# Second attention's preparation: parts of keys and rows on GpSimd, row products behind the high parts alone, own rows split ahead of half the weights

## The chip, the cores and the metric

The program runs on the 8 cores of one Trainium2 chip. Each core computes its own share of the output and nothing is exchanged between cores, so the time of a run is that of its slowest core, in device microseconds (us). TensorE (PE) multiplies matrices and writes to PSUM, ScalarE (ACT) and VectorE (DVE) read PSUM and SBUF, GpSimd (POOL) works on SBUF alone, SyncE (SP) issues DMAs. Each engine runs its instructions in order; between engines only semaphores order the work.

## What is computed

A transformer of two layers on 2048 tokens of width 128, each layer an attention and a mixture of experts, with a layer norm after each. The change lies in the second attention:

```python
def _L1_attn_ref(x, wq, wk, wv, wo):          # x: 1 x 2048 x 128; 16 heads of 64
    q, k, v = (proj(wq), proj(wk), proj(wv))  # proj: x @ w.T, split into heads
    scores = jnp.einsum('bhqd,bhkd->bhqk', q, k) * scale
    scores = jnp.where(causal, scores, -jnp.inf)
    probs = jax.nn.softmax(scores, axis=-1)
    out = jnp.einsum('bhqk,bhkd->bhqd', probs, v)
    return jnp.einsum('bse,he->bsh', out, wo)
...
x = _layernorm(x + _L1_attn_ref(x, L1_attn_wq, L1_attn_wk, L1_attn_wv, L1_attn_wo), axis=-1)
```

## The kernel before

Ahead of the second attention all cores do the same work on all tokens; from here on each core keeps 16 rows of every 128 as its own queries, 256 in all, and attends to all 2048 keys. For each head the product of the two weights, Wq Wk (`wqk`), is made at the end of the layer before and lies in PSUM banks 4 to 7. So a score is (own row) x `wqk` x (row), and the keys are the rows themselves, transposed (`xT`).

Products are kept exact to about float32 by splitting each operand in two: a high part (a copy into the type fp32r, which rounds) and a low part (the operand less its high part). `product` (L864 to L866) adds three matmuls: high x high, low x high, high x low. Every operand of a product therefore takes a copy and a subtraction.

The function `layer1_attention` has a preparation and a loop. The preparation, in order:

1. PE selects the own rows out of `x` (L1578), ACT copies them (`spread`, L1684), PE transposes them (L1583), which leaves the own rows' transpose in PSUM bank 1.
2. ACT makes `wqk_hi` in four pieces (L1687), DVE `wqk_lo` (L1727). ACT copies the transposed own rows to `xT_own` (L1689) and to `own_hi` (L1691); DVE makes `own_lo` from the two in SBUF (L1730). PE transposes `xT_own` back (L1587), which ACT stores as `x_own` (L1696), the rows that are added to the result at the end.
3. ACT makes `x_hi` (L1694) and DVE `x_lo` (L1733), four pieces each, from `xT`; `x_lo` lies over `xT`.
4. PE makes `qk` = own rows x `wqk` for eight pairs of heads, into banks 0 to 7 (48 matmuls of 128x256 on L864 to L866). ACT turns each bank into `qk_hi` (L1699), DVE into `qk_lo` (L1736). Between them ACT makes `rows_hi` (L1703) and DVE `rows_lo` (L1741) from `x`, four pieces each; `rows_lo` lies over `x`.
5. PE waits for all eight `qk_lo` and all four `x_lo` (L1603, L1604) and starts the loop.

The loop follows a list of steps that `layer1_steps` writes: "rows" is one matmul of high parts only (L1610), with a mask on the diagonal (L1612), from which DVE takes a row maximum (L1748); "peak" gathers the maxima of a block (L1753); "shift" has PE turn them (L1622) and DVE write them into row 0 of `qk_hi` (L1758), so that each score comes out less its maximum; "scores" is a `product` of keys and `qk` (L864 to L866), of which ACT makes exponentials twice, as `p_hi` (L1711) and `probs` (L1712), and POOL the low part `p_lo` (L1570); "sums" multiplies them with `rows` (L1650 to L1653); "denominator" and "mix" divide. The list begins with four "rows", one "peak", one "shift", and then the first "scores". POOL has nothing to do in the preparation but two memsets (L1562, L1564).

Of the kernel before, what the change touches and what calls it, by code (L numbers as in the profile page):

```python
# [12 lines left out]
F32 = mybir.dt.float32  # L13
# [5 lines left out]
ALU = mybir.AluOpType  # L19
ACT = mybir.ActivationFunctionType  # L20
# [1464 lines left out]
def layer1_attention(chip, weights, later, own):  # L1485
# [6 lines left out]
    with ExitStack() as ctx:  # L1492
# [30 lines left out]
        s_load, s_const = weights.s_load, sem("const")  # L1523
        s_xhi, s_xlo, s_own, s_own_sb, s_row, s_row_sb = sem("xhi"), sem("xlo"), sem("own"), sem("own_sb"), sem("row"), sem("row_sb")
# [4 lines left out]
        s_heads, s_heads_sb, s_out, s_y = sem("heads"), sem("heads_sb"), sem("out"), sem("y")  # L1529
        ROW_BANKS, SCORE_BANK, SCORE_BANKS, MIX_BANK, DEN_BANK = 2, 2, 3, 5, 7  # L1530
# [22 lines left out]
        with nc.Block() as block:  # L1553
# [6 lines left out]
            @block.gpsimd  # L1560
            def _(pool):
                nc.gpsimd.memset(row_max[:, :, :], -3.0e38).then_inc(s_const, 1)  # L1562
                pool.wait_ge(s_own, 1)
                nc.gpsimd.memset(chip.x[:, :, 0:1], 1.0).then_inc(s_ones, 1)  # L1564
                for u in range(len(UNITS1)):
# [116 lines left out]
            def _(act):  # L1682
                act.wait_ge(s_own, 1)
                nc.scalar.activation(spread[:, :, :].rearrange("p b e -> p (b e)"), ps[:, 0, :], ACT.Copy).then_inc(s_own_sb, 1)  # L1684
                for n in range(H1 // TB):
                    act.wait_ge(s_wqk, n + 1)
                    nc.scalar.activation(wqk_hi[:, weights.heads_of(n), :], ps[:, WQK_BANK + n, :].rearrange("p (h e) -> p h e", e=E), ACT.Copy).then_inc(s_whi, 1)  # L1687
                act.wait_ge(s_own, 2)
                nc.scalar.activation(chip.xT_own.rearrange("p (t j) -> p t j", j=OWN), ps[:, 1, :].rearrange("p (t j) -> p t j", j=Q0)[:, :, 0:OWN],  # L1689
                                     ACT.Copy).then_inc(s_own_sb, 1)  # L1690
                nc.scalar.activation(own_hi.rearrange("p (t j) -> p t j", j=OWN), ps[:, 1, :].rearrange("p (t j) -> p t j", j=Q0)[:, :, 0:OWN],  # L1691
                                     ACT.Copy).then_inc(s_own_sb, 1)
                for c in range(NC):
                    nc.scalar.activation(x_hi[:, chunk(c)], chip.xT[:, chunk(c)], ACT.Copy).then_inc(s_xhi, 1)  # L1694
                act.wait_ge(s_row, 1)
                nc.scalar.activation(chip.x_own[:, :, :].rearrange("p t e -> p (t e)"), ps[:, 2, 0:TQ * E], ACT.Copy).then_inc(s_row_sb, 1)  # L1696
                for n in range(PAIRS1):
                    act.wait_ge(s_qk, n + 1)
                    nc.scalar.activation(qk_hi[:, :, heads_of(n), :], ps[:, n, :].rearrange("p (h t j) -> p t h j", h=2, t=T), ACT.Copy).then_inc(s_hi, 1)  # L1699
                    if n < NC:  # L1700
                        if n == 0:
                            act.wait_ge(s_ones, 1)
                        nc.scalar.activation(rows_hi[:, n * TB:(n + 1) * TB, :], chip.x[:, n * TB:(n + 1) * TB, :], ACT.Copy).then_inc(s_rhi, 1)  # L1703
# [17 lines left out]
            def _(dve):  # L1721
# [3 lines left out]
                for n in range(H1 // TB):  # L1725
# [3 lines left out]
                dve.wait_ge(s_own_sb, 3)  # L1729
                nc.vector.tensor_tensor(own_lo[:, :], chip.xT_own[:, :], own_hi[:, :].bitcast(F32), ALU.subtract).then_inc(s_own_sb, 1)  # L1730
                for c in range(NC):
                    dve.wait_ge(s_xhi, c + 1)
                    nc.vector.tensor_tensor(x_lo[:, chunk(c)], chip.xT[:, chunk(c)], x_hi[:, chunk(c)].bitcast(F32), ALU.subtract).then_inc(s_xlo, 1)  # L1733
                for n in range(PAIRS1):
# [3 lines left out]
                    if n % 2:  # L1738
                        tiles = slice(n // 2 * TB, (n // 2 + 1) * TB)
                        dve.wait_ge(s_rhi, n // 2 + 1)  # L1740
                        nc.vector.tensor_tensor(rows_lo[:, tiles, :], chip.x[:, tiles, :], rows_hi[:, tiles, :].bitcast(F32), ALU.subtract).then_inc(s_rlo, 1)  # L1741
# [288 lines left out]
```

## Time and profile before

| | us |
|---|---|
| median of 3 runs | 738.04 (734.55 to 741.98) |
| the profiled execution | 733.5 |
| its slowest core, first to last instruction | 731.3 (core 3) |
| PE busy in it | 594.5 (81%) |
| DVE, ACT, POOL busy in it | 433.3, 381.9, 287.6 |

The last line of interest is the difference of 2.2 us between the time and the span, which lies around the instructions. Times in rows count from the span's start on the core that is named; without a name it is core 3. In a timeline each row has the start, the duration, the engine, the line, the operation, what it writes and reads, and in brackets how long its engine had been idle before it and which instruction ended that. The ends of matmuls are modelled. The granted clock is a share of 2.4 GHz: 1.00 is 2.4 GHz, 0.50 is 1.2 GHz.

### The profile page before, as it was taken

The numbers are of one execution on the slowest core, as the hardware profiler recorded it, in microseconds if no ns is written. First come the engines' busy times: TensorE is split into PE (matmuls) and PEld (weight loads), VectorE is DVE, ScalarE is ACT, GpSimd is POOL, SyncE is SP. The second block draws the span as 40 slices with busy tenths as digits, with TensorE's granted clock in tenths as the row PEclk, the third lists the DMA queues.
The fourth block names the chain that finished last, engine by engine and source line by source line (L and its number), as shares of the span: only waits on it lengthen the run. The fifth ranks groups of instructions, "written<-read, shape, count | busy, mean of one in ns | idle before, by whom it ended". The sixth has DMA issues, their size and how long they took to land. (4 is left out here: it accounts for less than half of the span.)

```text
span 731.3 us, 11189 instructions; the slowest of 8 cores (722.9 to 731.3 us)
## 1 busy us (share of the span) xinstructions
PE 594.5 (81%) x3488; PEld 432.0 (59%) x3488; DVE 433.3 (59%) x1288; ACT 381.9 (52%) x831; POOL 287.6 (39%) x325
## 2 busy tenths in 40 slices
PE   4695999999999987615987888926689899999796
PEld 1463656656566654514876776815456676677585
DVE  5069766966889963586453343466678764522334
ACT  2644478657856568572433343337334455574642
POOL 6000222322334348204564555400144576684351
PEclk9869899999999999756999899955798999999898
DMA  3202000200020340321111112142900000000000
GB/s 100 57 2 57 1 1 1 60 1 2 1 58 2 112 145 1 103 72 26 37 45 34 37 40 36 35 115 67 336 1 1 1 0 1 0 1 2 0 1 8
DMA packets 20075, 29.23 MB, mean 40 GB/s; under 512 B 2386, under 2 KB 14164, under 8 KB 19252
## 3 DMA queue, kind: packets, MB, share of 16 engines
q1 hardware_dynamic: 17524, 23.41, 11.2%
q0 software_dynamic: 2496, 5.12, 2.8%
q8 instruction: 31, 0.51, 0.3%
q14 instruction: 24, 0.20, 0.1%
HBM read 20.59 MB, written 3.74 MB: 33 GB/s over the span
## 5 line engine op out<-in xcount | busy, mean ns | idle before, releaser
L659 DVE CUSTOM_DVE_ANT_0 ps<-ps,const 128x384 f32<-128x384 f32 (+1 forms) x256 | 133.7, 565 | 32.0 <-PE ps L500 31.2
L608 ACT ACTIVATE a_probs<-ps 128x384 f32<-128x384 f32 (+1 forms) x256 | 110.2, 484 | 67.3 <-PE ps L518 66.4
L1570 POOL TENSOR_TENSOR a_p_lo<-a_probs,a_p_hi 128x512 fp32r<-128x512 f32 x72 | 88.7, 1236 | 73.0 <-ACT a_probs L1712 71.7
L518 PE MATMUL ps<-a_q_st,a_k_own 128*128 128x384 f32 (+1 forms) x256 | 93.2, 385 | 5.1 <-DVE a_row_max L659 5.0
L500 PE MATMUL ps<-a_k_own,a_q_st 128*128 128x384 f32 (+1 forms) x256 | 88.6, 368 | 9.7 <-DMA a_k_own<-a_k_st 4.9
L439 POOL TENSOR_SCALAR_AFFINE_SELECT a_probs<-a_probs 128x512 f32<-128x512 f32 x60 | 40.1, 669 | 128.1 <-ACT a_probs L608 128.1
L1711 ACT ACTIVATE a_p_hi<-ps 128x512 fp32r<-128x512 f32 x72 | 41.4, 574 | 75.4 <-PE ps L866 51.2
L518 PEld LDWEIGHTS ps<-a_q_st,a_k_own 128*128 128x128 f32 x256 | 47.6, 191 | 38.5 <-ACT a_probs L608 25.8
L443 POOL TENSOR_SCALAR_AFFINE_SELECT a_probs<-a_probs 128x512 f32<-128x512 f32 x60 | 38.7, 644 | 70.2 <-ACT a_probs L608 70.2
L1748 DVE TENSOR_REDUCE a_row_max<-ps 128x1 f32<-128x512 f32 (+3 forms) x80 | 47.9, 607 | 28.8 <-PE ps L1610 17.4
L500 PEld LDWEIGHTS ps<-a_k_own,a_q_st 128*128 128x128 f32 x256 | 48.8, 195 | 23.5 <-ACT a_vT L578 7.6
L1257 DVE TENSOR_TENSOR f_hT_lo<-ps,f_hT_hi 128x512 fp32r<-128x512 f32 x39 | 26.9, 691 | 57.7 <-ACT f_hT_hi L1133 43.0
L1127 ACT ACTIVATE f_hid<-ps 128x512 f32<-128x512 f32 x39 | 23.4, 599 | 72.3 <-PE ps L1028 41.1
L962 POOL DMA_INDIRECT z_rows<-f_out,f_target x39 | 38.6, 989 | 54.8 <-DVE f_out L1267 48.4
L534 PE MATMUL ps<-a_probs,a_v_pv 128*32 128x256 f32 (+2 forms) x704 | 53.0, 397 | 6.1 <-POOL a_probs L443 3.3
L950 POOL DMA_INDIRECT f_x_in<-x_rows,f_source x39 | 38.7, 991 | 37.0 <-DVE f_owner L1243 26.8
L1712 ACT ACTIVATE a_probs<-ps 128x512 f32<-128x512 f32 x72 | 41.0, 569 | 0.0
L1610 PE MATMUL ps<-a_x_hi,a_qk_hi 128*128 128x512 f32 (+3 forms) x80 | 32.8, 421 | 7.7 <-DVE a_row_max L1748 5.1
L659 DVE DVE_READ_ACCUMULATOR2_ANT a_row_max<- 128x1 f32 x256 | 36.3, 142 | 0.0
L1046 PE MATMUL ps<-f_w,f_hT_hi 128*128 x156 | 29.3, 312 | 6.9 <-ACT f_hT_hi L1133 6.9
L1773 DVE RECIPROCAL a_rec<-ps 128x512 f32<-128x512 f32 x8 | 26.9, 3358 | 7.3 <-PE ps L1660 7.3
L1650 PE MATMUL ps<-a_p_hi,a_rows_hi 128*128 128x512 f32 x72 | 30.2, 419 | 0.0
(307 smaller groups left out, 1375.7 us busy)
## 6 DMA issues: line engine op xcount, KB each, us to landing
f_w<-in_ffn SPq DMA_DIRECT2D x2, 3328.0 KB, 22.0
a_k_own<-a_k_st SPq DMA_DIRECT2D x16, 256.0 KB, 4.3
f_raw<-in_w SPq DMA_DIRECT2D x2, 2048.0 KB, 12.5
f_rows<-z_rows SPq DMA_DIRECT2D x8, 256.0 KB, 5.7
x<-in_x SPq DMA_DIRECT2D x4, 256.0 KB, 6.4
x_rows<-x SPq DMA_DIRECT2D x2, 512.0 KB, 3.9
f_x_in<-x_rows,f_source POOLq DMA_INDIRECT x39
z_rows<-f_out,f_target POOLq DMA_INDIRECT x39
```

Source lines behind the costliest of these rows:

```text
L439: nc.gpsimd.affine_select(out=pr[:, :, 0:P], in_=pr[:, :, 0:P], compare_op=ALU.is_gt, fill=0.0, base=0, pattern=[[0, G0], [1, P]], channel ...
L443: nc.gpsimd.affine_select(out=pr[:, :, 2 * P:], in_=pr[:, :, 2 * P:], compare_op=ALU.is_ge, fill=0.0, base=0, pattern=[[0, G0], [-1, P]], ...
L500: nc.tensor.matmul(bank[:, 0:(hi_t - lo + 1) * P], q_st[:, g % QB0, t * P:(t + 1) * P], k_own[:, b, a, lo * P:(hi_t + 1) * P], start=True, ...
L518: nc.tensor.matmul(ps[:, score_bank(u), (lo - kb + 1) * P:(hi_t - kb + 2) * P], k_own[:, b, a, kb * P:(kb + 1) * P], q_st[:, g % QB0, lo * ...
L534: last = nc.tensor.matmul(ps[quadrant(a), OUT_BANK + o % 2, u % TB * P:(v % TB + 1) * P], v_pv[:, b, kb, a, :], probs[:, (g * T + kb) % PB ...
L608: nc.scalar.activation(probs[:, (g * T + kb) % PB0, a, cols], ps[:, score_bank(u), cols], ACT.Exp, scale=SCALE0).then_inc(s_exp, 1)
L659: nc.vector.tensor_tensor_reduce(out=sc, in0=sc, in1=chip.const[:, CONST_MASK + (lo - t + 1) * P:CONST_MASK + (hi_t - t + 2) * P], scale=1 ...
L950: nc.gpsimd.indirect_dma_start(out=x_in[:, n % NG, :], out_offset=None, in_=x_rows[:, :], in_offset=bass.IndirectOffsetOnAxis(ap=source[:, ...
L1570: nc.gpsimd.tensor_tensor(p_lo[:, u % NLOW, lo:], probs[:, u % NRAW, lo:], p_hi[:, u % NPB, lo:].bitcast(F32), ALU.subtract).then_inc(s_p_ ...
L1711: nc.scalar.activation(p_hi[:, u % NPB, lo:], ps[:, SCORE_BANK + u % SCORE_BANKS, lo:], ACT.Exp, scale=SCALE1)
L1712: nc.scalar.activation(probs[:, u % NRAW, lo:], ps[:, SCORE_BANK + u % SCORE_BANKS, lo:], ACT.Exp, scale=SCALE1).then_inc(s_exp, 1)
L1748: nc.vector.reduce_max(row_max[:, t * HALVES1 + half, piece:piece + 1], ps[:, n % ROW_BANKS, 0:width], AX.X).then_inc(s_max, 1)
```

## The change

Six edits, all in the preparation. (a) `x_lo`, `rows_hi` and `rows_lo` are made by POOL, twelve instructions ahead of its first `p_lo`. (b) ACT makes `own_hi` after two of the four `wqk_hi`, DVE `own_lo` after two of the four `wqk_lo`, and straight from PSUM bank 1; `xT_own` is copied later, under a semaphore of its own. (c) PE starts the first `qk` products when half of `wqk_lo` is there, and waits for the rest ahead of the fifth. (d) The transposes back to `x_own` come behind the last product, in bank 4. (e) The loop's first "rows" waits for `qk_hi` alone. (f) The wait for all `qk_lo` stands at the first "shift", those for `x_lo` and for the copy of `x_own` (bank 4 is a bank of scores) at the first "scores".

```diff
 (POOL)
                 nc.gpsimd.memset(chip.x[:, :, 0:1], 1.0).then_inc(s_ones, 1)
+                for c in range(NC):
+                    pool.wait_ge(s_xhi, c + 1)
+                    nc.gpsimd.tensor_tensor(x_lo[:, chunk(c)], chip.xT[:, chunk(c)], x_hi[:, chunk(c)].bitcast(F32), ALU.subtract).then_inc(s_xlo, 1)
+                pool.wait_ge(s_ones, 1)
+                for c in range(NC):
+                    nc.gpsimd.tensor_copy(rows_hi[:, c * TB:(c + 1) * TB, :], chip.x[:, c * TB:(c + 1) * TB, :]).then_inc(s_rhi, 1)
+                for c in range(NC):
+                    pool.wait_ge(s_rhi, c + 1)
+                    nc.gpsimd.tensor_tensor(rows_lo[...], chip.x[...], rows_hi[...].bitcast(F32), ALU.subtract).then_inc(s_rlo, 1)
 (PE)
-                pe.wait_ge(s_own_sb, 2)
-                for b in range(TQ):
-                    last = nc.tensor.transpose(ps[:, 2, tile(b)], chip.xT_own[:, tile(b)], chip.ident)
-                last.then_inc(s_row, 1)
-                pe.wait_ge(s_own_sb, 4)
-                pe.wait_ge(s_wlo, H1 // TB)
+                pe.wait_ge(s_own_sb, 3)
+                pe.wait_ge(s_wlo, H1 // TB // 2)
                 for n in range(PAIRS1):
-                    if n == 2:
-                        pe.wait_ge(s_row_sb, 1)
+                    if n == 1:
+                        pe.wait_ge(s_own_xT, 1)
+                    if n == PAIRS1 // 2:
+                        pe.wait_ge(s_wlo, H1 // TB)
...
+                    if n == PAIRS1 - 1:
+                        pe.wait_ge(s_lo, OWN_BANK + 1)
+                        for b in range(TQ):
+                            last = nc.tensor.transpose(ps[:, OWN_BANK, tile(b)], chip.xT_own[:, tile(b)], chip.ident)
+                        last.then_inc(s_row, 1)
-                pe.wait_ge(s_lo, PAIRS1)
-                pe.wait_ge(s_xlo, NC)
+                pe.wait_ge(s_hi, PAIRS1)
                 pe.wait_ge(s_const, 4)
...
                     elif what == "shift":
                         pe.wait_ge(s_neg, n + 1)
+                        if n == 0:
+                            pe.wait_ge(s_lo, PAIRS1)
...
                     elif what == "scores":
+                        if n == 0:
+                            pe.wait_ge(s_xlo, NC)
+                            pe.wait_ge(s_row_sb, 1)
 (DVE)
-                dve.wait_ge(s_own_sb, 3)
-                nc.vector.tensor_tensor(own_lo[:, :], chip.xT_own[:, :], own_hi[:, :].bitcast(F32), ALU.subtract).then_inc(s_own_sb, 1)
...
+                wqk_low(0)
+                wqk_low(1)
+                dve.wait_ge(s_own_sb, 2)
+                nc.vector.tensor_tensor(own_lo.rearrange(...), ps[:, 1, :].rearrange(...)[:, :, 0:OWN], own_hi..., ALU.subtract).then_inc(s_own_sb, 1)
+                wqk_low(2)
+                wqk_low(3)
```

How this moves the instructions is seen on two engines. On DVE, between the parts of `wqk` and the first row maximum (`a_` stands ahead of the names of this attention; `y` and `x` are the tensors that hold own rows and rows), there stood before:

```order
L1727 TENSOR_TENSOR a_wqk_lo<-ps,a_wqk_hi 128x4x128 [waits a1_whi] x4
L1730 TENSOR_TENSOR a_own_lo<-y,a_own_hi 128x256 [waits a1_own_sb]
L1733 TENSOR_TENSOR a_x_lo<-xT,a_x_hi 128x512 [waits a1_xhi] x4
L1736 TENSOR_TENSOR a_qk_lo<-ps,a_qk_hi 128x16x32 [waits a1_hi] x2
L1741 TENSOR_TENSOR a_rows_lo<-x,a_rows_hi 128x512 [waits a1_rhi]
...
L1748 TENSOR_REDUCE a_row_max<-ps 128x1 [waits a1_rows,a1_const]
```

and now:

```order
L1748 TENSOR_TENSOR a_wqk_lo<-ps,a_wqk_hi 128x4x128 [waits a1_whi] x2
L1754 TENSOR_TENSOR a_own_lo<-ps,a_own_hi 128x256 [waits a1_own_sb]
L1748 TENSOR_TENSOR a_wqk_lo<-ps,a_wqk_hi 128x4x128 [waits a1_whi] x2
L1760 TENSOR_TENSOR a_qk_lo<-ps,a_qk_hi 128x16x32 [waits a1_hi] x8
L1768 TENSOR_REDUCE a_row_max<-ps 128x1 [waits a1_rows,a1_const]
```

Eight subtractions have left DVE, `own_lo` stands two pieces earlier, and the eight `qk_lo` follow each other. On PE, around the first row products, there stood before:

```order
L866 MATMUL ps<-a_own_hi,a_wqk_lo 128x256
L1610 MATMUL ps<-a_x_hi,a_qk_hi 128x384 [waits a1_const,a1_xlo,a1_lo]
L1612 MATMUL ps<-a_after_q,a_ident_bf 128x128
...
L1622 MATMUL ps<-a_ident_bf,a_neg_max 1x128 [waits a1_neg]
...
L864 MATMUL ps<-a_qk_hi,a_x_hi 128x512 [waits a1_shift]
```

and now:

```order
L866 MATMUL ps<-a_own_hi,a_wqk_lo 128x256
L1610 MATMUL ps<-const,y 128x128 [waits a1_lo]
L1610 MATMUL ps<-const,y 128x128
L1624 MATMUL ps<-a_x_hi,a_qk_hi 128x384 [waits a1_const,a1_hi]
L1626 MATMUL ps<-a_after_q,a_ident_bf 128x128
...
L1638 MATMUL ps<-a_ident_bf,a_neg_max 1x128 [waits a1_lo,a1_neg]
...
L864 MATMUL ps<-a_qk_hi,a_x_hi 128x512 [waits a1_shift,a1_row_sb,a1_xlo]
```

The waits for the low parts have moved from the first row product to the shift and the first score, and the two transposes stand between the last product and the first row product.

## Rows read from the trace of the kernel before

**Rows 1.** Timeline, second half of the preparation: last low part, loop's start, first score.
```profile
507.15 0.60 ACT L1699 ACTIVATE a_qk_hi<-ps 128x512 fp32r<-128x512 f32 x1 [0.23 <-PE ps L866]
508.80 0.28 PE L864 MATMUL ps<-a_own_hi,a_wqk_hi 128*128 128x256 f32 x1
512.59 0.28 PE L866 MATMUL ps<-a_own_hi,a_wqk_lo 128*128 128x256 f32 x1
514.69 0.68 DVE L1736 TENSOR_TENSOR a_qk_lo<-ps,a_qk_hi 128x512 fp32r<-128x512 f32 x1
515.42 0.59 PE L1610 MATMUL ps<-a_x_hi,a_qk_hi 128*128 128x384 f32 x1 [2.56 <-DVE a_qk_lo L1736]
516.25 1.05 DVE L1748 TENSOR_REDUCE a_row_max<-ps 128x1 f32<-128x384 f32 x2 [0.28 <-PE ps L1612]
517.83 1.36 DVE L1748 TENSOR_REDUCE a_row_max<-ps 128x1 f32<-128x512 f32 x2 [0.53 <-PE ps L1612]
520.80 0.80 PE L864 MATMUL ps<-a_qk_hi,a_x_hi 128*128 128x512 f32 x1 [0.77 <-DVE a_qk_hi L1758]
```
**Rows 2.** Stretches: us, busy (x instructions) of PE, PEld, DVE, ACT, POOL, clock, DMA, GB/s.
```profile
512.90:515.40 2.50, 0.00 (x0) 0.00 (x0) 2.50 (x6) 1.89 (x3) 0.00 (x0) 1.00 0.94 299
515.40:521.00 5.60, 3.66 (x13) 1.98 (x14) 3.83 (x7) 0.00 (x0) 0.00 (x0) 0.51 0.97 335
521.00:531.00 10.00, 7.83 (x33) 5.55 (x34) 5.72 (x12) 3.25 (x6) 4.24 (x3) 0.76 0.87 315
551.00:600.00 49.00, 45.55 (x210) 32.78 (x209) 34.80 (x50) 23.70 (x46) 28.96 (x24) 0.98 0.00 1
```
**Rows 3.** Timeline, first half of the preparation, up to the first product.
```profile
499.49 1.93 PE L1578 MATMUL ps<-x,const 128*32 128x128 f32 x32 [1.12 <-PEq L922]
501.97 2.06 ACT L1687 ACTIVATE a_wqk_hi<-ps 128x512 fp32r<-128x512 f32 x4
502.13 1.11 PE L1583 MATMUL ps<-const,y 128*128 128x128 f32 x4 [0.71 <-ACT y L1684]
502.60 2.48 DVE L1727 TENSOR_TENSOR a_wqk_lo<-ps,a_wqk_hi 128x512 fp32r<-128x512 f32 x4 [2.54 <-ACT a_wqk_hi L1687]
504.14 0.45 ACT L1691 ACTIVATE a_own_hi<-ps 128x256 fp32r<-128x256 f32 x1
504.41 2.24 ACT L1694 ACTIVATE a_x_hi<-xT 128x512 fp32r<-128x512 f32 x4
505.00 0.42 DVE L1730 TENSOR_TENSOR a_own_lo<-y,a_own_hi 128x256 fp32r<-128x256 f32 x1
505.33 2.49 DVE L1733 TENSOR_TENSOR a_x_lo<-xT,a_x_hi 128x512 fp32r<-128x512 f32 x4
505.47 0.58 PE L864 MATMUL ps<-a_own_hi,a_wqk_hi 128*128 128x256 f32 x1 [0.41 <-DVE a_own_lo L1730]
```
**Rows 4.** POOL by line, all of the span: duration in ns min/median/max.
```profile
L233 POOL TENSOR_TENSOR f_w_lo<-f_raw,f_w_hi x8: 1267/1274/1322, 277.8 to 294.6; 128x512 fp32r<-128x512 f32 x8
L1482 POOL CAST f_owner<-f_w x2: 1570/1570/1571, 596.2 to 597.8; 128x1664 fp32r<-128x1664 f32 x2
```
**Rows 5.** Timeline of the loop: POOL's first low part, and the exponential that waits.
```profile
523.66 1.28 POOL L1570 TENSOR_TENSOR a_p_lo<-a_probs,a_p_hi 128x512 fp32r<-128x512 f32 x1 [22.03 <-ACT a_probs L1712]
528.15 0.60 ACT L1711 ACTIVATE a_p_hi<-ps 128x512 fp32r<-128x512 f32 x1 [1.40 <-PE ps L1637]
```
**Rows 6.** DMA issues: transfer, queue, count, KB, median us from issue to landing.
```profile
y<-in_wv SPq DMA_DIRECT2D x1, 512.0 KB, 7.0
```
**Rows 7.** Timeline of the loop: POOL beside two subtractions or products of DVE.
```profile
529.07 1.20 DVE L1761 TENSOR_TENSOR a_wv<-a_wv,y 128x1024 f32<-128x1024 f32 x1
529.31 2.10 POOL L1570 TENSOR_TENSOR a_p_lo<-a_probs,a_p_hi 128x512 fp32r<-128x512 f32 x1 [1.20 <-ACT a_probs L1712]
543.18 1.27 POOL L1570 TENSOR_TENSOR a_p_lo<-a_probs,a_p_hi 128x512 fp32r<-128x512 f32 x1 [1.38 <-ACT a_probs L1712]
543.90 0.69 DVE L1777 TENSOR_TENSOR a_mixed<-ps,a_rec 128x512 f32<-128x512 f32 x1
```

More of the change, by code:

```diff
@@ L1564, in _ @@
                 nc.gpsimd.memset(chip.x[:, :, 0:1], 1.0).then_inc(s_ones, 1)
+                for c in range(NC):
[6 more added lines that the diff above has]
+                    pool.wait_ge(s_rhi, c + 1)
+                    nc.gpsimd.tensor_tensor(rows_lo[:, c * TB:(c + 1) * TB, :], chip.x[:, c * TB:(c + 1) * TB, :], rows_hi[:, c * TB:(c + 1) * TB, :].bitcast(F32),
+                                            ALU.subtract).then_inc(s_rlo, 1)
                 for u in range(len(UNITS1)):
@@ L1684, in _, with wqk_high @@
                 nc.scalar.activation(spread[:, :, :].rearrange("p b e -> p (b e)"), ps[:, 0, :], ACT.Copy).then_inc(s_own_sb, 1)
-                for n in range(H1 // TB):
+                def wqk_high(n):
                     act.wait_ge(s_wqk, n + 1)
                     nc.scalar.activation(wqk_hi[:, weights.heads_of(n), :], ps[:, WQK_BANK + n, :].rearrange("p (h e) -> p h e", e=E), ACT.Copy).then_inc(s_whi, 1)
+                wqk_high(0)
+                wqk_high(1)
                 act.wait_ge(s_own, 2)
-                nc.scalar.activation(chip.xT_own.rearrange("p (t j) -> p t j", j=OWN), ps[:, 1, :].rearrange("p (t j) -> p t j", j=Q0)[:, :, 0:OWN],
-                                     ACT.Copy).then_inc(s_own_sb, 1)
                 nc.scalar.activation(own_hi.rearrange("p (t j) -> p t j", j=OWN), ps[:, 1, :].rearrange("p (t j) -> p t j", j=Q0)[:, :, 0:OWN],
                                      ACT.Copy).then_inc(s_own_sb, 1)
+                wqk_high(2)
+                wqk_high(3)
+                act.wait_ge(s_own_sb, 3)
+                nc.scalar.activation(chip.xT_own.rearrange("p (t j) -> p t j", j=OWN), ps[:, 1, :].rearrange("p (t j) -> p t j", j=Q0)[:, :, 0:OWN],
+                                     ACT.Copy).then_inc(s_own_xT, 1)
                 for c in range(NC):
                     nc.scalar.activation(x_hi[:, chunk(c)], chip.xT[:, chunk(c)], ACT.Copy).then_inc(s_xhi, 1)
-                act.wait_ge(s_row, 1)
-                nc.scalar.activation(chip.x_own[:, :, :].rearrange("p t e -> p (t e)"), ps[:, 2, 0:TQ * E], ACT.Copy).then_inc(s_row_sb, 1)
                 for n in range(PAIRS1):
@@ L1699, in _ @@
                     nc.scalar.activation(qk_hi[:, :, heads_of(n), :], ps[:, n, :].rearrange("p (h t j) -> p t h j", h=2, t=T), ACT.Copy).then_inc(s_hi, 1)
[L1700 to L1703, printed above, removed]
+                act.wait_ge(s_row, 1)
+                nc.scalar.activation(chip.x_own[:, :, :].rearrange("p t e -> p (t e)"), ps[:, OWN_BANK, 0:TQ * E], ACT.Copy).then_inc(s_row_sb, 1)
                 for u, (m, kt) in enumerate(UNITS1):
@@ L1724, in _, with wqk_low @@
                 nc.vector.tensor_copy(after_q[:, :], chip.const[:, CONST_AFTER_Q:CONST_AFTER_Q + P]).then_inc(s_const, 1)
-                for n in range(H1 // TB):
+                def wqk_low(n):
                     dve.wait_ge(s_whi, n + 1)
@@ L1728, in _ @@
                                             wqk_hi[:, weights.heads_of(n), :].bitcast(F32), ALU.subtract).then_inc(s_wlo, 1)
-                dve.wait_ge(s_own_sb, 3)
-                nc.vector.tensor_tensor(own_lo[:, :], chip.xT_own[:, :], own_hi[:, :].bitcast(F32), ALU.subtract).then_inc(s_own_sb, 1)
-                for c in range(NC):
-                    dve.wait_ge(s_xhi, c + 1)
-                    nc.vector.tensor_tensor(x_lo[:, chunk(c)], chip.xT[:, chunk(c)], x_hi[:, chunk(c)].bitcast(F32), ALU.subtract).then_inc(s_xlo, 1)
+                wqk_low(0)
+                wqk_low(1)
+                dve.wait_ge(s_own_sb, 2)
+                nc.vector.tensor_tensor(own_lo.rearrange("p (t j) -> p t j", j=OWN), ps[:, 1, :].rearrange("p (t j) -> p t j", j=Q0)[:, :, 0:OWN],
+                                        own_hi.bitcast(F32).rearrange("p (t j) -> p t j", j=OWN), ALU.subtract).then_inc(s_own_sb, 1)
+                wqk_low(2)
+                wqk_low(3)
                 for n in range(PAIRS1):
@@ L1737, in _ @@
                                             qk_hi[:, :, heads_of(n), :].bitcast(F32), ALU.subtract).then_inc(s_lo, 1)
[L1738 to L1741, printed above, removed]
                 dve.wait_ge(s_const, 4)
```

2 lines of the change are left out of this document (added).

## The prediction

> **What bounds the kernel now.** I looked first at the timeline around the start of the loop, then at the busy shares by stretch, then back along the preparation. The timeline [rows 1] shows the stall at the loop's start: the last `qk` product begins at 512.59 and ends at 512.87, and the first row product begins at 515.42, after 2.56 us in which PE had nothing; the bracket names DVE's last `qk_lo`, which began at 514.69 and took 0.68. The stretch from 512.90 to 515.40 [rows 2] shows why: DVE is busy for 2.50 of 2.50 us with six instructions, PE for 0.00, and POOL for 0.00. So DVE's queue sets the loop's start, and POOL is free. What DVE still has to do there is partly not needed by the row product: that one reads high parts only. From 515.42 on the chain is: row products, four row maxima (516.25 to 519.19), peak, shift, and the first score at 520.80. Behind it the loop hangs on PE: from 551 to 600 PE is busy for 45.55 of 49.00 us [rows 2]. So a loop that starts earlier should end earlier by as much, unless something that does not move stops it.
>
> **The first product comes 1.16 us earlier.** Now PE's first product (505.47) waits for `own_lo`, which DVE makes at 505.00 after four `wqk_lo` (2.48 us from 502.60) [rows 3]. With the change, `own_hi` needs only the transposes, which end at 502.13 + 1.11 = 503.24, and takes 0.45: ready at 503.74 with 0.05 for the signal. Two of the four `wqk_lo` end at 502.60 + 1.24 = 503.84, and `own_lo` takes 0.42: 504.26. PE followed 0.05 later before, so the first product begins at 504.31 instead of 505.47. Half of `wqk_lo` is there by then; the other half follows by 504.26 + 1.24 = 505.50, long before the fifth pair needs it. The copy of `xT_own`, which PE waits for ahead of the second pair, costs about 0.45 on ACT behind the last two `wqk_hi` and ends near 505.2, within the first pair (six matmuls of 0.22). The two transposes that left the front cost nothing there, and nothing at their new place: PE waits then for ACT's last `qk_hi` (0.60) anyway. What SP issues hangs on the transposes at 502.13, which do not move.
>
> `own_lo` now reads PSUM instead of SBUF. In the rows a subtraction of 128x512 costs the same from either: four `wqk_lo` with one operand in PSUM took 2.48, four `x_lo` with both in SBUF 2.49 [rows 3], so I leave it at 0.42. The Trainium skill (VectorE: DVE Perf Modes, section on the TRN2 errata) has a fixed cost of 120 cycles for VectorE from PSUM and 58 from SBUF, which at 0.96 GHz would be an estimated 0.06 us more here and a gain of 2.94 instead of 3.0 in the sum below; the measured rows decide.
>
> **The products end 0.62 us earlier.** The 48 products ran at two speeds [rows 1, 3]: the first 15 from 505.47 to 508.80, 0.222 apart, the last 32 from 508.80 to 512.59, 0.118 apart, so TensorE's clock went from 1.2 to 2.4 GHz at about 508.7. If it rises at the same moment, the 1.16 us buy 1.16 / 0.222 = 5.2 products at the slow rate, which are then not run at the fast one: 5.2 x 0.118 = 0.62. If the rise moves along, the gain is the whole 1.16. I take 0.62: nothing in the change makes PE busier ahead of 504.31. The last product then ends at 512.25.
>
> **The row product waits for one copy, not for DVE's queue.** ACT's last `qk_hi` starts about 0.05 after the last product and takes 0.60 [rows 1]: 512.90, and PE's first row product follows at 512.95, 0.70 after the products instead of 2.55. That is another 1.85. ACT is not late for it: `xT_own` ends near 505.2, four `x_hi` take 2.24 [rows 3], so the first `qk_hi` starts near 507.4, and eight at 0.52 (2.06 / 4) would be through by 511.6 if PE were never late. DVE has only `qk_lo` left; its last starts with 512.95 and ends at 513.63. The first row maximum came 0.83 after the row product [rows 1], at 513.78, so DVE is just free. `qk_lo` is thus no longer waited for, and neither at the shift.
>
> **The maxima run closer.** The second pair of maxima stood idle for 0.53 before 517.83, waiting for PE [rows 1], while the clock granted was 0.51; from 512.90 to 515.40 it was still 1.00 [rows 2], though PE did nothing. The row products now begin 0.70 after the products and their first three fall into that time, so I take the 0.53 as gained; at the other end it is 0.
>
> Sum: 0.62 + 1.85 + 0.53 = **3.0 us** earlier for the first score (517.8 instead of 520.80), between 2.47 (no maxima gain) and 3.54 (the clock rising with the products).
>
> **What lies beside it.** POOL gets twelve instructions. A subtraction of this size took 1.274 there [rows 4], against about 0.62 on DVE. The copy of 128x512 to `rows_hi` has no row: the cast of 128x1664 took 1.570, so 512 / 1664 of that, 0.48, is the lower end, and the two-operand 1.274 the upper; I take 0.6, near the row of the same operation. POOL starts when the first `x_hi` ends (about 505.8) and has `x_lo` at 505.8 + 4 x 1.27 = 510.9; the first score wants it at 517.8, a slack of 6.9. `rows_hi` ends at 513.3 and `rows_lo` at 518.4 (521.1 at the upper end). Its next work, the first `p_lo`, began at 523.66 after 22.03 idle [rows 5] and would now be wanted at 520.7. At the upper end it is 0.4 late; the exponential that needs that `p_lo` came at 528.15, 3.2 us after `p_lo` ended, and waited for PE, so that costs nothing either. If POOL were later by more than about 3 us, the third exponential would wait on it. The transfer of `wv` lands 7.0 us after issue [rows 6], about 510.5, and is used at 529.07 [rows 7].
>
> **The sum against the time.** The profiled execution took 733.5, span 731.3 and 2.2 around it; less 3.0 that is 730.5. It stands 4.5 below the median of the runs shown, 738.04, so I give the median: 738.04 - 3.0 = **735.0**.
>
> **Rivals.**
>
> *GpSimd and VectorE block each other (slower).* If a `qk_lo` on DVE has to wait for the POOL instruction that runs, each of the eight costs up to 0.68 + 1.28 = 1.96 instead of 0.68, as POOL is busy without a break from 505.8 to 518.4. From 507.5 they would end at 523.2, and the row maxima, behind them in DVE's queue, start 6.95 later than at 516.25; less 0.53 that is 6.4 slower: 739.9 profiled, 744.4 as a median. It decides from 0.4 us of waiting per `qk_lo`, which uses up the 3.0. For it: a `p_lo` that ran beside DVE's `a_wv` took 2.10 instead of 1.27 [rows 7]. Against it: `a_wv` reads two tensors of SBUF; `a_mixed`, which like `qk_lo` reads one of PSUM and one of SBUF, took 0.69 beside a `p_lo` of 1.27, both unstretched. The Trainium skill (SBUF — State Buffer, section Summary: rules for kernel authors) has the one that starts second blocked when VectorE's instruction has two SBUF inputs and GpSimd's reads SBUF. By that rule no pair of this preparation blocks any more, since all such subtractions have left DVE; the trace agrees. Chance 0.05.
>
> *The clock gives half back (no change).* From 521 to 531 the granted clock was 0.76, that is about 4.8 us at half [rows 2]. If it rises at the same moment as before although scores start 3.0 earlier, those 3.0 us run at half rate and do 1.5 us of work: 732.0, 736.5 as a median; a later stall of the same kind could take the rest. The fixed moment at which I let the clock rise in the products speaks for it. Chance 0.20.
>
> *The clock never falls (faster).* PE's gap of 2.55 us is now 0.70, with transposes in it. If the clock then stays at 2.4 GHz through the maxima and first scores, the 4.8 us at half save another 2.4, and with the upper end of the sum 5.9 in all: 727.6, 732.1 as a median. Against it: PE was busy for 3.66 of 5.60 us from 515.40 to 521.00 [rows 2], at half clock, and still was not given the full one. Chance 0.12.
>
> *The change does not do what it says*, PE waiting for `x_lo` at the first score instead: it needs `x_lo` at 3.0 us each, over twice the row. Chance 0.02, time as before.
>
> **How the numbers follow.** The forecast has the remaining 0.61. Its own bounds and the two clock rivals span medians from 732.1 to 736.5, and a median of a few runs strays: the three shown lie between 734.55 and 741.98. So I give 730.5 to 740.0, which leaves out the blocking rival and little else. A measurement of this kernel can hardly tell less than 1% (7.4 us) from no change; the forecast is 0.4%. Faster by over 1% happens if the clock rival and a favourable spread meet: 0.09. Slower by over 1% is the blocking rival at its full price with some spread, or what I have not seen: 0.05. Within 1%: 0.86.
>
> **What would show it.** In the changed profile: `own_lo` ahead of the third `wqk_lo`, first product about 4.8 us after the selection matmuls' start (499.49 here [rows 3]) against 6.0; a gap of about 0.7 between last product and first row product, ended by ACT's `qk_hi`; DVE's first maximum right behind the last `qk_lo`; first score 3.0 sooner after the selection than the 21.3 us of before; POOL busy with `x_lo` at 1.27 each and its first `p_lo` without lateness; no wait on `x_lo`. I am wrong if `qk_lo` on DVE becomes longer than 0.7, if the wait in front of the first score names POOL, or if the distance from first to last exponential grows by what the start gained.

## The result, and the profile after

The changed kernel takes 732.71 us (median of 23 runs, 729.93 to 748.37), the kernel before 735.98 in 23 runs of the same session. The ratio, which leaves disturbed runs out and so is not quite that of the medians, is 0.9948, 95% interval 0.9929 to 0.9967: 3.8 us faster, between 2.4 and 5.2. The forecast was 3.0 us, and a change within 1%. The prediction held that less than 1% can hardly be told from no change; the interval, from 23 runs of each, excludes zero all the same. The absolute 735.0 stands 2.3 above the measured median, mostly because the three runs of before (738.04) lay 2.06 above the 23.

The profiled execution took 731.19, its slowest core (7) 728.9. The cores do not begin the second attention together: in this profile the selection of own rows starts near 474 us on cores 0 to 3 and between 491 and 502 on cores 4 to 7. That lies ahead of the change: in the run of the kernel before that stands beside the first experiments the spans of cores 0 to 3 were 707.6 to 711.3, those of cores 4 to 7 724.5 to 736.1. So below every time is counted from the start of that selection on the same core (before: 499.49 on core 3 [rows 3]; after: 501.73 on core 7), and medians are over the eight cores of a profile. The timeline of after, core 7, first the rows that answer to [rows 3]:

```profile
501.73 1.93 PE L1590 MATMUL ps<-x,const 128*32 128x128 f32 x32 [1.12 <-PEq L922]
505.52 0.38 ACT L1711 ACTIVATE a_own_hi<-ps 128x256 fp32r<-128x256 f32 x1 [0.23 <-PE ps L1595]
506.04 0.41 DVE L1754 TENSOR_TENSOR a_own_lo<-ps,a_own_hi 128x256 fp32r<-128x256 f32 x1
506.51 0.58 PE L864 MATMUL ps<-a_own_hi,a_wqk_hi 128*128 128x256 f32 x1 [1.03 <-DVE a_own_lo L1754]
```

`own_lo` begins 4.31 after the selection's start (before 5.51) and the first product 4.78 after it (before 5.98). Then the rows that answer to [rows 1] and [rows 5]:

```profile
507.76 5.05 POOL L1569 TENSOR_TENSOR a_x_lo<-xT,a_x_hi 128x512 fp32r<-128x512 f32 x4 [3.89 <-ACT a_x_hi L1719]
509.75 5.51 DVE L1760 TENSOR_TENSOR a_qk_lo<-ps,a_qk_hi 128x512 fp32r<-128x512 f32 x8 [2.03 <-ACT a_qk_hi L1722]
509.82 0.28 PE L864 MATMUL ps<-a_own_hi,a_wqk_hi 128*128 128x256 f32 x1
512.75 2.29 POOL L1572 CAST a_rows_hi<-x 128x512 fp32r<-128x512 f32 x4
513.62 0.28 PE L866 MATMUL ps<-a_own_hi,a_wqk_lo 128*128 128x256 f32 x1
514.58 0.44 PE L1624 MATMUL ps<-a_x_hi,a_qk_hi 128*128 128x384 f32 x1 [0.47 <-ACT a_qk_hi L1722]
515.00 4.96 POOL L1575 TENSOR_TENSOR a_rows_lo<-x,a_rows_hi 128x512 fp32r<-128x512 f32 x4
515.21 1.02 DVE L1768 TENSOR_REDUCE a_row_max<-ps 128x1 f32<-128x384 f32 x2
516.43 1.29 DVE L1768 TENSOR_REDUCE a_row_max<-ps 128x1 f32<-128x512 f32 x2 [0.20 <-PE ps L1626]
519.22 0.47 PE L864 MATMUL ps<-a_qk_hi,a_x_hi 128*128 128x512 f32 x1 [0.86 <-DVE a_qk_hi L1778]
521.40 1.27 POOL L1582 TENSOR_TENSOR a_p_lo<-a_probs,a_p_hi 128x512 fp32r<-128x512 f32 x1 [1.45 <-ACT a_probs L1733]
525.82 0.60 ACT L1732 ACTIVATE a_p_hi<-ps 128x512 fp32r<-128x512 f32 x1 [1.32 <-PE ps L1656]
```

The row product (514.58) now stands 0.68 behind the last product (513.62 + 0.28) and its bracket names ACT's `qk_hi`; the 2.56 of before named DVE's `qk_lo`. DVE runs its eight `qk_lo` without a pause from 509.75 to 515.26 and goes straight to the maxima: the row at 515.21 has no bracket. The first score stands at 519.22, 17.49 after the selection, before 21.31 [rows 1, 3]. POOL's first `p_lo` has 1.45 of idle ahead of it, so POOL was not late. Two short stalls remain, 0.20 ahead of the second maxima and 0.86 ahead of the score.

The stretches of the same core (columns as in [rows 2]):

```profile
506.51:513.90 7.39, 7.39 (x50) 7.37 (x50) 5.28 (x9) 6.69 (x13) 6.14 (x7) 0.78 0.82 253
513.90:519.22 5.32, 2.45 (x14) 1.28 (x13) 4.45 (x8) 2.15 (x3) 5.32 (x7) 1.00 0.98 335
519.22:523.40 4.18, 4.14 (x15) 3.24 (x16) 1.60 (x5) 1.08 (x2) 2.00 (x2) 0.59 1.04 321
523.40:543.90 20.50, 16.15 (x81) 10.79 (x81) 16.42 (x24) 8.92 (x18) 11.25 (x9) 1.00 0.32 117
```

The maxima (513.90 to 519.22) run at a granted clock of 1.00, where before it was 0.51 [rows 2]; the clock is half only after the first score, here for 3.4 us.

Medians over the eight cores, in us after the selection's start:

| | before | after | gained |
|---|---|---|---|
| first product | 5.98 | 4.78 | 1.20 |
| products end | 13.59 | 12.51 | 1.08 |
| gap to the row product | 2.48 | 0.69 | 1.79 |
| row product to first score | 5.28 | 4.69 | 0.59 |
| first score | 21.35 | 17.93 | 3.42 |
| first score to last exponential (range) | 143.5 to 145.2 | 143.1 to 145.2 | |

(The row of before on first score to last exponential leaves out cores 4 and 5, where a granted clock of 0.81 made the attention some 11 us longer.) What the start gains arrives at the end here.

Medians of one profile stray by some tenths: in a second profile of the change (the first run under "The three timed again") the products end at 12.77 and the first score stands at 18.29, a gain of 3.06. And the distance from first score to last exponential is not always kept: of the partial kernels below, four (POOL's work alone, the wait alone, the earlier products alone, all but the wait) have one to three cores whose clock is half for 20.5 us behind the row products, and there it is 148.1 to 148.5. Why these cores stay at half clock longer is not shown.

### The profile page after: what moved, and what is told of

It is laid out like the page before. It is cut to its first block and busy times, and to the rows that moved or that the text cites. A ratio compares the mean times of both kernels' runs of the same rounds, so it can differ in the third digit from the quotient of the medians.

```text
span 728.9 us, 11191 instructions; the slowest of 8 cores (702.0 to 728.9 us)
## 1 busy us (share of the span) xinstructions
PE 597.0 (82%) x3488; PEld 435.7 (60%) x3488; DVE 428.6 (59%) x1280; ACT 380.4 (52%) x827; POOL 300.9 (41%) x337
## 5 line engine op out<-in xcount | busy, mean ns | idle before, releaser
L500 PE MATMUL ps<-a_k_own,a_q_st 128*128 128x384 f32 (+1 forms) x256 | 90.4, 380 | 8.9 <-DMA a_k_own<-a_k_st 4.5
L500 PEld LDWEIGHTS ps<-a_k_own,a_q_st 128*128 128x128 f32 x256 | 51.2, 205 | 21.5 <-ACT a_vT L578 6.9
```

What stands on the lines that cost most here:

```text
L500: nc.tensor.matmul(bank[:, 0:(hi_t - lo + 1) * P], q_st[:, g % QB0, t * P:(t + 1) * P], k_own[:, b, a, lo * P:(hi_t + 1) * P], start=True, ...
```

## The experiments

The theory after the result: three edits work in a row (own rows earlier, row product behind ACT alone, DVE rid of eight subtractions), POOL's work is hidden, and the clock follows PE's work. The rivals: one edit alone brings it; POOL's load costs something that the gain covers; the clock's moments are fixed. All first scores below are in us after the selection's start (medians: before 21.35, after 17.93, in the second profile 18.29). Single times are given beside the run of before on the same chip; with one run each they carry no verdict on a few us, and the milestones do.

### One part of the change at a time

**POOL's work alone**: before, with (a) and nothing else.

```diff
 (POOL)
+                for c in range(NC): ... x_lo ...
+                for c in range(NC): ... rows_hi ...
+                for c in range(NC): ... rows_lo ...
 (ACT, DVE)
-                ... rows_hi ...
-                ... x_lo ...
-                ... rows_lo ...
```

> The kernel before with edit (a) alone: x_lo, rows_hi and rows_lo on POOL; all waits and the split of the own rows as before. Counted from the start of the selection matmuls to the first score, which took 21.2 to 21.4 us before and 17.5 (four cores) or 18.2 to 18.8 (four cores) with the change. If DVE's queue was what held the loop (theory): the last qk_lo ends about 0.7 after the last qk_hi, the gap of PE falls from 2.0 to 2.7 us to about 1.35, and the first score comes at about 20.0. If POOL and DVE block each other: qk_lo longer than 0.7, and no gain or a loss. If the wait for the low parts was the cause and not DVE's other work: 21.3, no gain.

734.65 (before 737.88). First score at 19.95 (18.96 to 20.45), 1.4 earlier. The row product still waits for DVE, but DVE has less ahead of it:

```profile
512.56 0.45 PE L1620 MATMUL ps<-a_x_hi,a_qk_hi 128*128 128x384 f32 x1 [1.41 <-DVE a_qk_lo L1739]
```

1.41 of waiting instead of 2.56 [rows 1], and each `qk_lo` beside a busy POOL still takes 0.69.

**The wait alone**: before, with the row product behind `qk_hi`, and the waits for `qk_lo` and `x_lo` at shift and score.

```diff
-                pe.wait_ge(s_lo, PAIRS1)
-                pe.wait_ge(s_xlo, NC)
+                pe.wait_ge(s_lo, 2)
+                pe.wait_ge(s_hi, PAIRS1)
...
+                        if n == 0:                      # first shift
+                            pe.wait_ge(s_lo, PAIRS1)
...
+                        if n == 0:                      # first score
+                            pe.wait_ge(s_xlo, NC)
```

> The kernel before with edits (e) and (f) alone: the first row product waits for qk_hi, for two qk_lo (its bank) and not for x_lo; everything else as before, so DVE still makes x_lo and rows_lo. Theory (DVE's queue holds the loop): PE's row product comes 1.8 us earlier, but the row maximum stands behind the last rows_lo in DVE's queue, so the first maximum moves by at most 0.4 and the first score, with the pause between the maxima gone, by 0.4 to 0.9: 20.4 to 20.9 us after the selection's start. Rival (PE's wait is what costs): the whole 1.85 is gained, 19.5.

738.45 (737.88). First score at 21.18, 0.2 earlier, less than expected. The row product comes much sooner, and nobody can use it:

```profile
514.91 0.41 PE L1610 MATMUL ps<-a_x_hi,a_qk_hi 128*128 128x384 f32 x1 [0.73 <-DVE a_qk_lo L1740]
516.21 0.68 DVE L1745 TENSOR_TENSOR a_rows_lo<-x,a_rows_hi 128x512 fp32r<-128x512 f32 x1
516.81 1.02 DVE L1752 TENSOR_REDUCE a_row_max<-ps 128x1 f32<-128x384 f32 x2
```

The maximum stands behind the last `rows_lo` in DVE's queue and starts without a pause when that ends, at 16.8 as before. The wait on PE was removed, the queue behind it on DVE was not.

**The earlier products alone**: before, with (b), (c) and (d) as in the diff of the change, waits at the loop's start as before.

```diff
+                pe.wait_ge(s_own_sb, 3)
+                pe.wait_ge(s_wlo, H1 // TB // 2)
...
+                        last = nc.tensor.transpose(ps[:, OWN_BANK, tile(b)], ...)   # behind the last product
...
                 pe.wait_ge(s_lo, PAIRS1)
                 pe.wait_ge(s_xlo, NC)
```

> The kernel before with edits (b), (c) and (d) alone: own rows split ahead of half the weights, products from half of wqk_lo, transposes back behind the products; DVE and ACT keep x_lo, rows_hi and rows_lo, and the row product waits for all low parts. Theory: the first product comes at 4.8 us instead of 6.0, but x_lo on DVE starts no earlier, because x_hi does not, and DVE's queue is nearly full from there to the loop, so the first score gains only 0.2 to 0.6: 20.7 to 21.1. Rival (the products set the start): 0.6 to 1.2 gained, 20.1 to 20.7.

737.9 (737.88). First product at 4.78, products end between 12.2 and 13.4, as in the full change; first score at 20.6, 0.7 earlier. That is above the 0.2 to 0.6 of the theory and inside the rival's 0.6 to 1.2.

```profile
507.46 2.50 DVE L1752 TENSOR_TENSOR a_x_lo<-xT,a_x_hi 128x512 fp32r<-128x512 f32 x4
516.86 0.44 PE L1615 MATMUL ps<-a_x_hi,a_qk_hi 128*128 128x384 f32 x1 [1.95 <-DVE a_qk_lo L1755]
```

On all cores the last `qk_lo` ends at 15.3 (DVE starts them only behind `x_lo`), whenever the products end; before it ended between 15.9 and 16.4. So the rival was right in part: before, late products still held DVE up, by the 0.7 that is gained. With earlier products DVE's queue alone sets the start.

**All but the wait**: the change, with the row product behind the eight `qk_lo` again.

```diff
-                pe.wait_ge(s_hi, PAIRS1)
+                pe.wait_ge(s_lo, PAIRS1)
```

> The changed kernel with one wait put back: the first row product waits for all eight qk_lo (the first half of edit (f) undone). Theory: the last qk_lo ends 0.7 us after the last qk_hi, so the row product and the first maximum come 0.6 to 0.7 later, and so does the first score: 18.1 where it was 17.5. By the forecast's term of 1.85 for this wait and DVE's work together, most of it (1.2) belongs to (a). Rival (the wait for the high parts alone carries the 1.85): 19.3.

735.25 (737.88). First score at 19.1. The wait is worth 1.2 by medians; between cores whose products end within 0.1 of each other, 0.7 to 0.8, and the rest is products that end 0.36 later in this run though they start at the same 4.78, so under a clock that rose later. The rows show the price, PE waiting for DVE and then DVE idle until PE delivers:

```profile
518.54 0.44 PE L1624 MATMUL ps<-a_x_hi,a_qk_hi 128*128 128x384 f32 x1 [1.19 <-DVE a_qk_lo L1760]
519.17 1.02 DVE L1768 TENSOR_REDUCE a_row_max<-ps 128x1 f32<-128x384 f32 x2 [0.68 <-PE ps L1626]
```

Alone the parts bring 1.4, 0.2 and 0.7, together 2.3; the whole change brings 3.4 (3.1 in its second profile). Each makes PE or DVE ready earlier, and the loop starts with the later of the two. So the rival that one edit brings it falls: the wait is worth 0.2 with DVE's queue full and 0.7 to 0.8 with it empty.

### What POOL's load costs

**`x_lo` back on DVE**, `rows_hi` and `rows_lo` left on POOL: now both engines subtract tensors of SBUF at the same time.

```diff
 (POOL)
-                for c in range(NC): ... x_lo ...
 (DVE, ahead of qk_lo)
+                for c in range(NC):
+                    dve.wait_ge(s_xhi, c + 1)
+                    nc.vector.tensor_tensor(x_lo[...], chip.xT[...], x_hi[...], ALU.subtract).then_inc(s_xlo, 1)
```

> The changed kernel with x_lo back on DVE, ahead of the qk_lo; POOL makes rows_hi and rows_lo from 2 us after the selection's start, so DVE's x_lo (two SBUF operands) run beside POOL's subtractions. If such a pair excludes each other (theory, from the 2.10 us beside a_wv): x_lo on DVE or rows_lo on POOL is stretched to well over its 0.68 or 1.27 us, by up to the other's length, and if DVE is the one that waits, x_lo ends at up to 13 us instead of 8.5 and the first score comes 1 to 4 us later than with the change (17.5 to 18.8). If they do not exclude each other: x_lo 0.69 each, done at 8.5, and the first score is at most 0.5 later, since DVE catches up within the eight qk_lo (0.64 each against products of 0.71 a pair). qk_lo with one operand in PSUM stays at 0.69 in both.

735.87 (735.2). First score between 20.66 and 20.89, nearly all of the gain lost. The tiles by duration (ns, smallest, median, largest), first this kernel, then the change:

```profile
L1757 DVE TENSOR_TENSOR a_x_lo<-xT,a_x_hi x4: 678/1664/1779, 508.4 to 513.3; 128x512 fp32r<-128x512 f32 x4
L1572 POOL TENSOR_TENSOR a_rows_lo<-x,a_rows_hi x4: 1282/1509/1747, 506.9 to 511.1; 128x512 fp32r<-128x512 f32 x4
```

```profile
L1569 POOL TENSOR_TENSOR a_x_lo<-xT,a_x_hi x4: 1279/1288/1293, 507.8 to 511.5; 128x512 fp32r<-128x512 f32 x4
L1760 DVE TENSOR_TENSOR a_qk_lo<-ps,a_qk_hi x8: 678/691/693, 509.7 to 514.6; 128x512 fp32r<-128x512 f32 x8
```

With both inputs in SBUF a DVE subtraction grows from 0.68 to 1.66 and more beside POOL, and POOL's from 1.28 to as much as 1.75: the two all but take turns. From the start of POOL's first to the end of DVE's last (506.94 to 514.01) the eight take 7.07; one behind the other they would take 7.45, by the 2.49 of four `x_lo` alone [rows 3] and the 4.96 of the change's four `rows_lo`. With one input in PSUM neither grows. The Trainium skill (SBUF — State Buffer, section Summary: rules for kernel authors) says that of a VectorE instruction with two SBUF inputs and a GpSimd instruction that reads SBUF the second to issue is blocked until the first ends; the 7.07 nearly agrees with it. The rival of the prediction thus described something real that this change does not meet, since it takes every such subtraction off DVE.

**POOL late on purpose**: the change, with four more subtractions (5.1 us) ahead of `x_lo`, into a buffer that is overwritten later.

```diff
+                for c in range(NC):
+                    pool.wait_ge(s_xhi, c + 1)
+                    nc.gpsimd.tensor_tensor(p_lo[:, c, :], chip.xT[...], x_hi[...], ALU.subtract).then_inc(s_late, 1)
+                pool.wait_ge(s_late, NC)
```

> The changed kernel with four subtractions of 128x512 more on POOL ahead of x_lo, into a buffer that is not yet in use, 5.05 us in all. Theory (POOL has 6.9 us of slack to the first score and about 3 more to the third exponential): x_lo ends at 16.1 after the selection's start, still before the first score, which does not move (17.5 to 18.8); rows_lo ends at 23.3, the first p_lo is late by 2 to 4, and the third exponential waits for it by at most 0.5. Rival (POOL is near the path after the change): the first score or the third exponential moves by most of the 5.

732.33 (735.2). First score between 17.50 and 18.84, as in the change:

```profile
511.41 4.98 POOL L1573 TENSOR_TENSOR a_x_lo<-xT,a_x_hi 128x512 fp32r<-128x512 f32 x4
517.83 0.47 PE L864 MATMUL ps<-a_qk_hi,a_x_hi 128*128 128x512 f32 x1 [0.86 <-DVE a_qk_hi L1782]
518.59 4.96 POOL L1579 TENSOR_TENSOR a_rows_lo<-x,a_rows_hi 128x512 fp32r<-128x512 f32 x4
```

`x_lo` ends 1.4 ahead of the score and the score's bracket still names DVE. `rows_lo` ends at 23.3, the first `p_lo` is up to 3.7 late, and the third exponential comes at most 0.5 later (24.64 to 26.2 against 24.05 to 26.19). So up to the third exponential POOL has 5 us of room but for that half microsecond. Behind it the delay may cost more. On three of the four cores whose first score stands at 17.5 to 17.6, one more stretch of half clock begins near 28.7 after the selection, and the last exponential comes at 163.3; cores of the change whose first score stands at 17.5 to 17.7 reach it at 160.6 to 161.3. Neither profile of the change has this stretch. The same 3.4 us after the selection, first on core 7 here, then on core 7 of the change:

```profile
529.05:532.46 3.41, 3.41 (x13) 2.05 (x12) 1.30 (x4) 1.07 (x2) 0.73 (x1) 0.50 0.10 35
```

```profile
530.56:533.97 3.41, 3.41 (x22) 2.38 (x21) 2.26 (x5) 1.61 (x4) 1.44 (x2) 1.00 0.00 0
```

That the late POOL causes it is not shown, and one run's time of 732.33 cannot tell.

### What the clock does

Two kernels fill PE's waits with matmuls whose result nobody reads; all else is the change. **Filled maxima**: eleven matmuls of 128x512 between the last product and the first score. **Filled from the start**: seven more, of bf16 and 128x256, ahead of the transposes and of the first product. The edits in short:

```diff
+                def fill(count):
+                    for _ in range(count):
+                        nc.tensor.matmul(ps[:, SCORE_BANK + 1, :], x_hi[:, tile(0)], x_hi[:, chunk(0)], start=True, stop=True, ...)
+                fill(2)                        # ahead of the wait for qk_hi
...
+                            fill(2)            # ahead of the third row product
+                            fill(4)            # ahead of the first shift's wait
+                            fill(3)            # ahead of the first score's waits
 (second kernel also)
+                early(3)                       # ahead of the own rows' transposes
+                early(4)                       # ahead of the wait for own_lo
```

> The changed kernel with eleven matmuls of 128x512 more on PE into an unused bank, in the waits from the last product to the first score (two ahead of the row products, two behind the second, four ahead of the shift, three ahead of the first score); their results are not used. Theory (the clock falls because PE works little there, and what is lost is half of the 3.4 to 6.8 us at half clock behind the first score): the granted clock stays at 1.00 through the first score and the third exponential comes 1 to 2.5 us sooner after the first score, against 6.6 to 7.4 with the change. Rival (the fall does not hang on these gaps, or DVE sets the pace there): the same distance, and the first score up to 0.5 later because of the matmuls in front of it.

> As the run with eleven matmuls more, and seven small ones (128x256, bfloat16) besides, three ahead of the own rows' transposes and four ahead of the first product, in PE's waits there. Theory: the clock rises earlier than 3.1 to 6 us behind the first product, so that most of the 48 products are spaced 0.118 us apart instead of 0.222, and they end 0.7 to 1.8 earlier than the 12.1 to 13.4 after the selection's start of the changed kernel; the first score follows by as much as ACT allows (its eight qk_hi at 0.52 cannot end before 12.0, so at most about 1). Rival: the clock rises at its own moments and nothing moves by more than 0.3.

The first: 729.92 (735.2). First score at 17.45 to 18.55, then the clock stays full for 8 us more, and the third exponential comes 5.3 after the score instead of 6.6 to 7.4. The half-clock stretch is not gone; it comes later, near 26 on seven cores and near 43 on all. The last exponential ends 159.9 to 162.4 after the selection (change 160.6 to 164.0).

The second: 726.80 (735.2). First score at 16.8 on six cores, last exponential at 158.6 to 161.1. The timeline of its slowest core, and two stretches of it:

```profile
506.78 4.87 DVE L1779 TENSOR_TENSOR a_qk_lo<-ps,a_qk_hi 128x512 fp32r<-128x512 f32 x8 [2.00 <-ACT a_qk_hi L1741]
515.58 0.47 PE L864 MATMUL ps<-a_qk_hi,a_x_hi 128*128 128x512 f32 x1
```

```profile
503.00:510.00 7.00, 6.02 (x49) 5.83 (x50) 5.00 (x10) 7.00 (x15) 5.22 (x5) 1.00 0.76 174
510.00:515.58 5.58, 5.15 (x26) 2.98 (x26) 4.72 (x9) 1.88 (x3) 5.58 (x7) 1.00 0.98 311
```

The products run at 1.00 (0.78 over the same work in the change) and end as early as 10.72. The full clock begins 3.4 to 6.2 after the selection on these six cores, and at 8.4 and 8.6 on the other two, where the seven matmuls show no effect (7.9 to 10.8 in the kernels with nothing in front of the products). Then DVE's eight `qk_lo`, which end at 12.9, set the first score: with PE at full clock the preparation is DVE's again. So the clock has no fixed moments; on most cores it rises earlier where PE has worked earlier, and it stays up longer where PE's waits are filled.

**The three timed again** (11, 7 and 6 runs, beside 16 of before): the change, the kernel filled from the start, and that with fifteen more matmuls in two later waits of the loop.

```diff
+                fills = {behind_wv: 6, steps.index(("denominator", 1)): 9}
...
+                    if at in fills:
+                        fill(fills[at], ...)
```

> The changed kernel itself, unaltered, timed beside the two that follow: ratio to the kernel before 0.995 (3 to 4 us), first score at 17.4 to 18.9 us after the selection's start, as in its own profile.

> The run with eighteen matmuls more ahead of the first score, timed. Theory (the clock, and not the work, holds the time behind the first score): from the selection's start to the last exponential 158.6 to 161.1 against 160.6 to 164.0 of the change, so about 2 us less in the time than the changed kernel, ratio to the kernel before about 0.992. Rival (single runs differ by as much, 729.9 and 726.8 were chance): the ratio of the changed kernel, 0.995.

> As that one, and fifteen matmuls more in two waits of PE in the loop, six behind the second shift while DVE is at a_wv (a wait of 1.5 us) and nine ahead of the second denominator (a wait of 2.2 us). Theory: the half-clock stretches that begin about 25 and 40 us after the selection's start (3.4 and 3.4 to 6.8 us) go away, and half of them is gained: 1.7 to 5 us more, from selection to last exponential about 156 to 158. Rival: DVE sets the pace in both places, so that PE at full clock waits for it, and the time stays within 1 us of the run before it.

| | us | ratio to before (736.44) | 95% |
|---|---|---|---|
| the change | 733.95 | 0.9950 | 0.9927 to 0.9973 |
| filled from the start | 730.89 | 0.9904 | 0.9868 to 0.9941 |
| and in the loop | 732.85 | 0.9908 | 0.9872 to 0.9945 |

The first line repeats the result. Both filled kernels beat before, but their intervals overlap that of the change, so that they beat it is not shown. Why the third is no better than the second is read from its cores (us, mean granted clock):

```profile
core 0: 724.1 us, clock 0.860
core 1: 724.2 us, clock 0.850
core 2: 732.5 us, clock 0.834
core 3: 732.2 us, clock 0.837
core 4: 720.3 us, clock 0.919
core 5: 726.7 us, clock 0.912
core 6: 722.6 us, clock 0.917
core 7: 727.1 us, clock 0.911
```

On cores 4 to 7, once the clock has risen (3.5 to 8.6 after the selection), no half-clock stretch is left up to the last exponential but one of 3.4 us on core 6, and the last exponential ends after 157.6 to 159.3. On cores 0 to 3 the granted clock was 0.81 from 4 to 6 us after the selection to beyond the last exponential, which came after 172 us. These cores had begun the attention 11 to 27 us ahead, and two of them (2 and 3) become the slowest. In this profile of the second kernel cores 2 and 3 show 0.81 from about 10 us on, but for 6.8 us at half, and a last exponential at 172 to 173. Whether the fillers cause it is open: cores 4 and 5 of the kernel before had such a stretch too, and cores 0 to 3 of the change 5 to 6 us of it at the attention's end.

## Why the prediction was right, and where not

**The first product** was forecast 1.16 earlier, 4.8 after the selection; 1.20 and 4.78 on every core. `own_lo` from PSUM takes 0.41, from SBUF 0.42 [rows 3], and the `qk_lo` 0.69 like `x_lo`. The Trainium skill (VectorE: DVE Perf Modes, section on the TRN2 errata) has a larger fixed cost from PSUM, by which an estimated 0.06 would have been lost; these rows do not show it.

**The products' end** is the step that was mis-sized: forecast 0.62, measured 1.08 (0.82 in the second profile of the change). I had let the clock rise at the same moment, since nothing made PE busier ahead of the first product, and kept the other case (the whole 1.16) as the upper end. It lies nearer to the upper end. The moment at which the full clock begins differs by some 3 us between the cores of one profile, so means over more of them tell more. In the three kernels whose first product stands at 5.98 (before, POOL's work alone, the wait alone; 24 cores) it begins 10.14 after the selection, in the seven profiles with the first product at 4.78 and nothing filled in ahead of it (56 cores) 9.25. So the clock's rise moved by 0.9 of the 1.2, and the products' end by 1.06 (13.77 to 12.71). The kernel filled from the start shows the same from the other side.

**The row product's wait** was forecast at 0.70 instead of 2.55; it is 0.69 on all cores, ended by ACT. "DVE is just free" also held, and closer than thought: its last `qk_lo` ends in the moment when PE's row product is ready, so the first maximum follows the row product by 0.62 instead of the 0.83 that I had carried over.

**The maxima** were forecast to gain 0.53 and gained 0.59, partly by another route, so that the size is in part luck: the first maximum follows the row product sooner (0.62 instead of 0.73 by medians), which the term did not have, and the pause ahead of the second pair is not gone but shrank from 0.53 to 0.20, on a core that had the full clock there.

**The sum**: 3.0 forecast, 3.42 measured at the first score (3.06 in the second profile), inside its bounds of 2.47 and 3.54. By terms, 0.46 more came from the products, 0.06 less from the row product's wait and 0.06 more from the maxima; that makes 3.46, against 3.42 for the medians of the first score itself. Four cores, those whose clock is still full at the first score, gained 3.8, the other four 2.9.

**POOL**: `x_lo` forecast to end at 11.4 and `rows_lo` at 18.9; measured 11.05 and 18.2, the copy at 0.57 for the 0.6 taken. The claim that only a delay of some 3 us would reach the third exponential agrees with the late kernel: 3.7 late cost 0.5 at most there.

**The rivals.** Blocking did not occur, and the kernel with `x_lo` on DVE shows when it would. The clock did not give half back: the half-clock stretch became shorter, 3.4 us on four cores and 6.8 on the other four, against 6.8 to 13.7. It did not vanish either, as the third rival had it. That shortening hardly shows in the distance from first score to last exponential. PE never waited for `x_lo`.

Of the expectations four missed in size: the wait alone gained less than thought, as DVE's queue stood behind it; the earlier products alone gained more, as before the products had still held DVE up; all but the wait lost more by medians than thought, for the clock; and fifteen more matmuls in the loop did not bring the 1.7 to 5 us that were expected of them, with one die at 0.81.

## What to carry to other kernels

Where two engines meet at a loop's start, ask of each edit which of the two it makes ready earlier: a wait taken from PE is worth little (0.2 here) while the consumer's queue is as full as before, and three edits worth 2.3 us alone brought 3.1 to 3.4 together. Work moved to GpSimd cost nothing up to the first score, for two reasons that can be read beforehand, an idle row in the trace and no VectorE instruction with two SBUF inputs beside it. When work is pulled ahead on TensorE, let the granted clock's rise move with the work (here by 0.9 of 1.2 us) rather than stand at a fixed moment.

## What the runs showed of the hardware that was not expected

Subtractions of two SBUF tensors on DVE and on POOL at the same time all but take turns: four on DVE took 5.56 us instead of 2.50. Matmuls that filled the waits kept the granted clock at 1.00 through the first score and 8 us more, but in the kernel with most of them a whole die ran at 0.81: 172 us from selection to last exponential, against 158 to 159 on the other die in the same execution. In a profile of the kernel with fewer of them two cores of a die ran at 0.81 while the other two had 1.00.
